# Graph layer 3: the last 11 of 49 destination tiles by gathered rows and one-hot products

**Profile.** How to read it: one execution, slowest core, us unless ns; L and a number is a source line. 1 busy time by engine, 2 the same in 40 slices (tenths; PEclk the granted TensorE clock), 3 DMA queues, 4 the chain that set the end, 5 groups by cost and what they waited for, 6 DMA issues and landing times.

```text
span 6568.5 us, 99072 instructions
## 1 busy us (share of the span) xinstructions
PE 4911.4 (75%) x36573; PEld 4064.4 (62%) x36573; DVE 2691.7 (41%) x7772; ACT 1023.8 (16%) x2929; POOL 1522.3 (23%) x1600
## 2 busy tenths in 40 slices
PE   2888477777776244444443649999999999999998
PEld 1555255555554244443443338888888888888887
DVE  5888444444444454554446452222222222222222
ACT  3888311111112100000000320000000000000000
POOL 1000155555553465555552000000000000000000
PEclk9999788888888566666666769999999999999999
DMA  3111211121111232322221024444444444444444
GB/s 115 73 73 74 66 50 51 50 52 50 50 49 30 70 77 67 74 71 71 65 68 40 0 88 148 146 147 152 145 149 146 147 152 147 147 149 145 151 147 147
DMA packets 235594, 629.91 MB, mean 96 GB/s; under 512 B 64193, under 2 KB 129639, under 8 KB 235104
## 3 DMA queue, kind: packets, MB, share of 16 engines
q1 hardware_dynamic: 184688, 520.10, 24.3%
q0 software_dynamic: 50688, 107.11, 6.7%
HBM read 568.80 MB, written 58.59 MB: 96 GB/s over the span
## 4 chain that ended last, share of the span: by engine, by line
PE 60%; DVE 13%; issue 11%; another core or an unknown queue 11%; ACT 3%; SPq 1%; DMA 0%; POOL 0%; DVEq 0%; ACTq 0%; POOLq 0%
PE ps L1385 23%; PE pt L1385 17%; PE ps L1221 6%; PE pt L1422 4%; PE ps L1411 3%; PE ps L1273 3%; DVE E L1743 2%; PE pt L1205 2%; ACT A L855 1%; DVE B L1798 1%; DVE arena L1839 1%; ACT E L1057 1%; DVE C L1529 1%; PE ps L1354 1%
## 5 line engine op out<-in xcount | busy, mean ns | idle before, releaser
L1221 PE MATMUL ps<-E,arena 128*128 128x288 f32 (+7 forms) x3116 | 875.1, 439 | 279.8 <-DVE E L1743 137.4
L723 POOL DMA_INDIRECT arena<-table,src_i x782 | 742.9, 950 | 1207.4 <-DMA table<-A 666.4
L738 POOL DMA_INDIRECT E<-gat_table,src_i x782 | 754.8, 965 | 701.6 <-DVE arena L1839 348.1
L1221 PEld LDWEIGHTS ps<-E,arena 128*128 128x128 f32 x3116 | 561.1, 213 | 532.7 <-issue 328.1
L1385 PE MATMUL ps<-E,arena 128*128 128x256 f16 x6860 | 762.0, 274 | 108.4 <-DVEq L1995 97.2
L1385 PEld LDWEIGHTS ps<-E,arena 128*128 128x128 fp8e4 x6860 | 674.5, 98 | 191.0 <-issue 109.7
L1385 PE MATMUL ps<-A,arena 128*128 128x256 f16 x6860 | 762.1, 274 | 14.0 <-DVE A L2018 14.0
L1385 PEld LDWEIGHTS ps<-A,arena 128*128 128x128 fp8e4 x6860 | 674.5, 98 | 96.6 <-issue 15.2
L1743 DVE SCALAR_TENSOR_TENSOR E<-arena,pt 128x512 f32<-128x512 bf16 x782 | 531.9, 742 | 174.3 <-remote 91.4
L1273 PE MATMUL ps<-arena,B 128*128 128x144 f32 x2332 | 538.9, 385 | 53.3 <-issue 49.3
L1385 PE MATMUL pt<-E,arena 128*128 128x256 f16 x5145 | 567.4, 273 | 0.0
(11 more groups left out here) (305 smaller groups left out, 4139.7 us busy)
## 6 DMA issues: line engine op xcount, KB each, us to landing
arena<-adj SPq DMA_DIRECT2D x497, 784.0 KB, 4.3
adj<-E SPq DMA_DIRECT2D x49, 784.0 KB, 3.3
O<-dst_rows SPq DMA_DIRECT2D x112, 224.0 KB
arena<-table,src_i POOLq DMA_INDIRECT x782
E<-gat_table,src_i POOLq DMA_INDIRECT x782
E<-in_etype SPq DMA_DIRECT2D x781, 16.0 KB
weight_e<-tile_flags SPq DMA_DIRECT2D x216, 32.0 KB
rel_i<-tile_flags SPq DMA_DIRECT2D x216, 32.0 KB
```

The costliest lines, as they stand in the source:

```text
L723: pool.indirect_dma_start(out=rows_ring[:, k % RING, :], out_offset=None, in_=table, in_offset=bass.IndirectOffsetOnAxis(ap=src_i[:, k:k + ...
L738: pool.indirect_dma_start(out=att_rows[:, b % 3 * AB + at, :], out_offset=None, in_=gat_table, in_offset=bass.IndirectOffsetOnAxis(ap=src_ ...
L1221: mm = pe.matmul(ps[m % 4][:, (lo - WD * m) * BASES:(hi - WD * m) * BASES], rows_ring[:, k % RING, :], m_ring[:, k % MS, lo - first_dst(k) ...
```

**Old kernel.**

- time, median of 3: 6594.84 us (6592.92 to 6595.23)
- profiled execution: its time, its span: 6570.28 us, 6568.5 us
- mean granted TensorE clock: 0.861
- PE busy: 4911.4 us, 75%
- DVE, ACT, POOL busy: 2691.7, 1023.8, 1522.3 us
- last stage (4300 to 4600 us): PE busy: 297.21 of 300 us, clock 0.99
- same stretch: DVE, ACT, POOL busy: 72.25, 17.00, 0 us
- same stretch: share of DMA engines, traffic: 0.45, 147 GB/s

**Computes.**

```python
def _appnp(x, src, dst, norm, n_nodes):
    h = x
    def step(xk, _):
        msg = norm[:, None] * xk[src]
        agg = jax.ops.segment_sum(msg, dst, num_segments=n_nodes)
        return ((1.0 - ALPHA) * agg + ALPHA * h, None)
    xK, _ = jax.lax.scan(step, x, None, length=K)        # K = 10
    return xK
# src, dst: the edges and one loop for each node; norm = deg_inv_sqrt[src] * deg_inv_sqrt[dst]
h = jnp.maximum(_layernorm(x, axis=-1), 0.0)
x = x + jax.nn.relu(_appnp(h, src, dst, norm, n))
```

**Patch.** Of the 49 destination tiles of a step, 38 stay dense. The last 11 are made from their edges: 178 tiles of 128 sorted edges. For each edge tile GpSimd gathers the 128 source rows (512 bytes each: both fp16 halves) from DRAM, VectorE makes a one-hot matrix of the destinations (128x256, fp16), and one product for each destination tile that the edge tile touches adds the rows up. The edge products stand in TensorE's order between the dense tiles, about 4.7 edge tiles behind each dense one. For this SyncE stores every split tile to DRAM, and the gathers of a step begin when all 49 tiles of the step before have landed; a store of the whole table precedes the first step. Gathered rows have a ring of 5 groups of 4 tiles. The adjacency ring has six slots instead of seven, six PSUM banks serve the dense tiles and two the others, the loops of a step are written out, and the first dense tile of a step takes its source tiles in the order in which they are finished, waiting for the last ones one after the other (`LATE`).

```diff
-ADJ_SLOTS = 7
+ADJ_SLOTS = 6
+POOLED = 11
+DENSE = NT - POOLED
+EG, ERING, EHOT = 4, 5, 4
...
+        edge_first = near_first[DENSE]
+        EDGE_TILES = TILES - edge_first
+        EGROUPS = (EDGE_TILES + EG - 1) // EG
+        step_plan, done_order = [], []
+        for j in range(DENSE):
+            step_plan.append(("dense", j))
+            done_order.append(j)
+            upto = EDGE_TILES if j == DENSE - 1 else j * EDGE_TILES // DENSE
+            for x in range(sum(kind == "edge" for kind, _ in step_plan), upto):
+                step_plan.append(("edge", x))
+                for i in range(DENSE, NT):
+                    if near_last[i] == edge_first + x:
+                        done_order.append(i)
+        place = {i: p for p, i in enumerate(done_order)}
+        LATE = {0: NT - 8, NT - 8: NT - 4, NT - 4: NT - 2, NT - 2: NT - 1, NT - 1: NT}
...
 # SyncE
+                    sp.wait_ge(sem("lower"), NT)
+                    sp.dma_start(table_v, nodes(E)).then_inc(sem("y_out0"), 16)
...
+                            def keep_tile(p):
+                                sp.wait_ge(sem("lower"), pairs * (2 * NT) + (half * NT + NT + p + 1))
+                                settle(sp)
+                                sp.dma_start(to_v[:, done_order[p], :], new[:, done_order[p], :]
+                                             ).then_inc(sem(f"y_out{1 - half}"), 16)
+                            for p, i in enumerate(done_order):
+                                if i < DENSE:
+                                    sp.wait_ge(sem("multiplied"), pairs * (2 * NT) + (half * NT + p + 1))
+                                    settle(sp)
+                                    u = i % ADJ_SLOTS
+                                    load_adj(u, i + ADJ_SLOTS if i + ADJ_SLOTS < DENSE else u)
+                                if p:
+                                    keep_tile(p - 1)
+                            keep_tile(NT - 1)
...
 # GpSimd
+                    with pool.Fori(0, STEPS // 2) as pairs:
+                        for half in range(2):
+                            pool.wait_ge(sem(f"y_out{half}"), pairs * (16 * NT) + (16 * NT if half else 16))
+                            settle(pool)
+                            for g in range(EGROUPS):
+                                pool.wait_ge(sem("edge_used"), pairs * (2 * EGROUPS) + (half * EGROUPS + g + 1))
+                                settle(pool)
+                                for k in range(group_size(g)):
+                                    tile = edge_first + g * EG + k
+                                    pool.indirect_dma_start(
+                                        out=y_rows[:, g % ERING, k, :], out_offset=None, in_=(table, x_spill)[half],
+                                        in_offset=bass.IndirectOffsetOnAxis(ap=src_i[:, tile:tile + 1], axis=0)
+                                    ).then_inc(y_in[g % ERING], 16)
...
 # TensorE
-                            pe.wait_ge(sem("lower"), pairs * (2 * NT) + (half + 1) * NT)
-                            settle(pe)
...
+                            for kind, x in step_plan:
+                                if kind == "dense":
...
+                                    for p, i in enumerate(done_order):
+                                        if x == 0 and p in LATE:
+                                            pe.wait_ge(sem("lower"), pairs * (2 * NT) + (before + LATE[p]))
+                                            settle(pe)
+                                        mm = pe.matmul(bank_of(x)[:, 0:2 * D], adj_ring[:, u, i * P:(i + 1) * P],
+                                                       y[:, i, :], start=(p == 0), stop=(p == NT - 1))
...
+                                    continue
+                                g, k, tile = x // EG, x % EG, edge_first + x
+                                if k == 0:
+                                    # waits: the rows of group g have landed (y_in), its one-hots are made
...
+                                of = [i for i in near(tile) if i >= DENSE]
+                                for i in of:
...
+                                    mm = pe.matmul(bank_of(i)[:, 0:2 * D], step_hot[g % EHOT][:, k, i % 2 * P:(i % 2 + 1) * P],
+                                                   y_rows[:, g % ERING, k, :].bitcast(F16),
...
+                                if k == group_size(g) - 1 and tile < TILES - 1:
+                                    mm.then_inc(sem("edge_used"), 1)
...
 # VectorE
+                            def edge_hots(g):
+                                back = 0 if g == 0 else g - EHOT if g < EHOT else g - EHOT + 1
+                                dve.wait_ge(sem("edge_used"), pairs * (2 * EGROUPS) + (half * EGROUPS + ERING + back))
+                                for k in range(group_size(g)):
+                                    at = edge_first + g * EG + k
+                                    a = dve.tensor_scalar(step_hot[g % EHOT][:, k, :], iota_y, dst_f[:, at:at + 1], UNIT,
+                                                          ALU.is_equal, MUL)
+                                a.then_inc(sem("edge_hot_made"), 1)
+                            for p, tile in enumerate(done_order):
+                                for g in hot_at.get(p, ()):
+                                    edge_hots(g)
```

More of the change, by code:

```diff
@@ L38 @@
 WL2 = D + 2 * HEADS
-ADJ_SLOTS = 7
+ADJ_SLOTS = 6
+POOLED = 11
+DENSE = NT - POOLED
+EG, ERING, EHOT = 4, 5, 4
+AS_KEPT_FIRST = 4
 ADJ_PITCH = 1 << 13
@@ L89, in build @@
                       "coef_made": "scaled", "adj_in0": "hist_ready", "adj_in1": "hist_used", "adj_in2": "hist_zero", "adj_in3": "hist_started",
-                      "adj_in4": "table0", "adj_in5": "y_stored", "adj_in6": "nodes3", "part_done": "step_link",
+                      "adj_in4": "table0", "adj_in5": "y_stored", "y_out0": "spilled", "y_out1": "gat_back", "edge_used": "as_kept", "edge_hot_made": "x_free", "part_done": "step_link",
                       "flags_in0": "reloaded0", "flags_in1": "reloaded1", "dst_row_in0": "reloaded2",
@@ L228, in build @@
         d_rows16 = C[0:PARTS, 2 * AH * P:2 * AH * P + AH * P // 2].bitcast(BF16)
+        y_rows = arena[:, ADJ_SLOTS * NP // 4:ADJ_SLOTS * NP // 4 + EG * ERING * D].rearrange("p (g k f) -> p g k f", k=EG, f=D)
         ones, iota_f = Dw[:, MARK:MARK + P], Dw[:, MARK + P:MARK + 2 * P]
@@ L251, in build @@
         w_gat, w1, w2, b1 = sb("w_gat", [P, D]), sb("w1", [P, FF]), sb("w2", [P, 4, D]), sb("b1", [P, 4])
+        step_hot = [v.bitcast(F16).rearrange("p (k d) -> p k d", d=2 * P) for v in (
+            rows.rearrange("p k f -> p (k f)")[:, 0:EG * P], rows.rearrange("p k f -> p (k f)")[:, EG * P:2 * EG * P],
+            rel_i[:, 0:EG * P], weight_e[:, 0:EG * P])]
+        iota_y = w_gat[:, :].bitcast(BF16)
         bn_st, bn = sb("bn_st", [P, 14, 6]), sb("bn", [P, 4])
@@ L276, in build, with group_size, group_place @@
                 after_tile[k].setdefault(min(last_tile[2 * i + 1] + late, TILES), []).append(i)
+        edge_first = near_first[DENSE]
[13 more added lines that the diff above has]
+        LATE = {0: NT - 8, NT - 8: NT - 4, NT - 4: NT - 2, NT - 2: NT - 1, NT - 1: NT}
+        def group_size(g):
+            return min(EG, EDGE_TILES - g * EG)
+        def group_place(g):
+            seen = 0
+            for kind, x in step_plan:
+                if kind == "edge" and x == g * EG:
+                    return seen
+                seen += kind == "dense" or any(near_last[i] == edge_first + x for i in range(DENSE, NT))
+        hot_at = {}
+        for g in range(EGROUPS):
+            hot_at.setdefault(max(0, group_place(g) - 2), []).append(g)
+        adj_loads = [len(range(u, DENSE, ADJ_SLOTS)) for u in range(ADJ_SLOTS)]
+        row_loads = [16 * sum(group_size(g) for g in range(r, EGROUPS, ERING)) for r in range(ERING)]
         ps = [ctx.enter_context(nc.psum_tensor(f"ps{k}", [P, 512], F32)) for k in range(4)]
@@ L288, in by_tile_head, with bank_of @@
             return v.rearrange("p (h t) -> p t h", t=AT)[:, 1:AB + 1, :]
+        step_banks = [ps[0][:, :], ps[1][:, :], ps[2][:, :], ps[3][:, :], pt[0][:, 0:512], pt[0][:, 512:1024]]
+        edge_banks = [pt[1][:, 0:512], pt[1][:, 512:1024]]
+        def bank_of(i):
+            return step_banks[i % ADJ_SLOTS] if i < DENSE else edge_banks[i % 2]
         def batch_rows(b, k, n):
@@ L304, in build @@
         CREDIT_SUM, CREDIT_EV = SLOTS * GT, 4
+        y_in = [node_part[k] for k in range(4)] + [sem("first_in0")]
+        y_in_before = [16 * sum(min(CB, TILES - q * CB) for q in range(r, BATCHES, RGROUPS)) for r in range(4)] \
+            + [16 * len(range(0, ABATCHES, 3))]
         def settle(eng):
@@ L537, in after_l2 @@
                         load_adj(u, u)
[L538 to L541, removed]
-                                settle(sp)
[L543 to L547, removed]
+                    sp.wait_ge(sem("lower"), NT)
```

(105 more changed lines are left out.)

**Predicted.** TensorE bounds the steps before; after, GpSimd's gathers form a second chain, about 240 us a step. Saving 25 us a step, 250 in ten, gave 6595 - 250 + 15 = 6360 us, 8 times in 10 between 6305 and 6470 us.

**Outcome.** Change in run time: +5.3%.

The changed kernel takes 6932.81 us, median of 8 (6917.68 to 6957.8), where the kernel before takes 6588.73 us on the same chip: 1.053 times as long, 95% interval 1.0509 to 1.055. The forecast was 6360 us, faster. The profiled execution took 6984.08 us, 0.7% above the median.

What follows compares the result with a forecast made beforehand.

Steps and rivals of the forecast that it cites:

- the price of a product: TensorE in the ten steps: 0.109 us each, back to back, from 147 products in 16.06 us.
- 2112 products of a step at 0.109 us, 231 us: TensorE in a step: 38 x 49 dense products and about 250 for edge tiles, at the old price.
- TensorE alone give 34: Each step: 34 us saved if only TensorE counted, by fewer products and most of the 2.8 us turn.
- GpSimd as a second chain of 240 us a step: GpSimd's gathers, waits, first wait and last landing: about 240 us a step, so 25 us saved.
- a gather every 1.25 us: GpSimd unhindered: 0.95 us of work and 0.30 us of issue, so 178 gathers take 223 us.
- the first rows in use: Turn of a step: first gathered group there some 14 us after the last product, after splits and store.
- the store of the whole table: Before the first step: a wait of about 10 us, like the 3136 KB that took 13.5 us.
- Gathers slowed to 1.6 us by the other traffic: GpSimd beside adjacency loads and stores: 300 us a step, kernel ends about 6945 us; slower given 0.08.
- the sum 6595 - 250 + 15: Whole kernel: 250 us saved in ten steps and 15 us added make 6360 us.

**Why the prediction was wrong.**

The cause: while GpSimd issues gathers (indirect DMAs of 128 rows) one behind the other, TensorE gets its instructions, from the seventh or eighth gather on, only at intervals of 0.70 us and multiples of it. Gathers added to the kernel before, which no engine waits for, made it 1.356 times as long (8895 us); without its gathers the changed kernel takes 6255 us instead of 6933. By what means the gathers do this, no run shows.

The step that failed is the price of a product: the 0.109 us that it takes while GpSimd is idle was used beside the gathers as well. TensorE's chain and GpSimd's were worked out apart, as if they met only at semaphores, and what gathers cost TensorE was put at nothing. Point by point:

- 2112 products of a step at 0.109 us, 231 us. The count held: 2810 products less in ten steps are 2120 in each. Without the gathers they cost that price, and the kernel was 0.0475 of 6564 us faster, 31 us a step, where the prediction had TensorE alone give 34. Beside the gathers they do not: in the 301 us of the step from 4841 us, 82% of the chain of waits are products, 247 us where 2120 x 0.109 are 231, since a product that comes alone stands there with 0.27 us, or with 0.37 us at the lower clock of 1.2 GHz; 15% are "issue", 46 us, in which TensorE waited for nothing that the profile shows; the rest is mostly the turn and the first wait for gathered rows.
- GpSimd as a second chain of 240 us a step. The terms that could be read came out: a gather every 1.25 us, 178 in a row issued in 222 us (223 forecast), the first rows in use 12.8 us behind the last dense product (14 forecast), the store of the whole table 13.8 us (13.5 in the row read, about 10 booked). But the chain never ran by itself: in the step from 4841 us GpSimd waited 54 us for TensorE's edge products, so the 240 us were not measured.
- Gathers slowed to 1.6 us by the other traffic, and 6945 us, as the way to the other side. The time came close by chance, the mechanism was another: a gather still took 0.95 us and followed 0.30 us behind the one before it in its group, and GpSimd lost its time waiting for TensorE to free the ring.
- Beside adjacency loads the DMA engines were not the limit: with as many rows brought by ScalarE's DMA queue they were 62% busy, and the time was 1.0006 of before.
- In the sum 6595 - 250 + 15 only about 10 of the 15 us have a term, the store of the whole table; it changes nothing here.

Written-out code was my first explanation, and wrong: with TensorE's loop written out alone, the kernel took 0.9996 of before. The Trainium skill ("Runtime: NRT & Kernel Launch", Instruction fetch mechanics) has it that the sequencer streams its code in 16 KiB pages and that this is mostly hidden. The runs agree: 24 pages, 0.39 MB, in 300 us, and TensorE busy in 297.43 of them.

The kernel before could have raised the question. In its earlier stage with gathers (1000 to 1200 us), TensorE's weight loads waited 112 times for "issue" in 200 us, up to 5.7 us; in 300 us of the steps (4300 to 4600 us) they did so once, for 3.0 us at the turn of a step. The waits view of the earlier stage (engine, line, what it waited for: us, times, longest us):

```profile
PEld ps L1221 <- issue: 37.6, 112, 5.7
```

These waits alone prove nothing, since that code also waits in other ways; but the duration of a product was taken from a stretch in which GpSimd does nothing, and used for one in which it is busy for more than half of the time (164 of 300 us).

**What to carry to other kernels.**

A duration that was read where an engine stands idle holds only there: before new work is put on that engine, look for a stretch in which both already run, and try the new load alone, beside the old kernel and with nobody waiting for it; here that run took 8895 us instead of 6564. As timed here, long runs of GpSimd gathers are not free for a TensorE that lives from many short products: break them up with pauses, gather less, or move what can be moved to a hardware DMA queue. Pauses alone would hardly have saved this change: at 1.40 us for each, 178 gathers and the 13 us until the first rows are in use make 262 us of a step that took 265 before (my estimate from the measured figures; not tried). And where idle time is put down to "issue", compare its stretches with what every other engine does at that moment.

**What the runs showed of the hardware.**

- Gathers at 1.25 us each starve TensorE from the seventh or eighth in a row on, to 95 products in 241 us (2161 in 238 us otherwise), and for up to 27 us behind the last. In fours with pauses of about 1.8 us, they left it at full speed (58 products in 6 us at 4886 us). The clock goes with it: 0.51 in the starved 241 us, 0.99 behind them.
- Starved instructions stand 0.70 us or a multiple of it apart, and gathers that meet them can be 1.40 us apart instead of 1.25. It looks as if both took turns at one thing that needs 0.70 us each time. What that is, no run here shows; it is neither the DMA engines' time (20% busy in the starved 241 us, and idle in 12 us of the tail, in which TensorE got 5 products) nor the fetching of code (the loop was held, and no page was fetched from 4900 to 5500 us).
- The Trainium skill ("SBUF — State Buffer", Who interferes with whom) says that "DMA never contends with a compute engine" and that "PE and ACT never wait on anyone". It speaks of the ports of SBUF. For rows that ScalarE's DMA queue brought, the runs agree (1.0006 of before). For rows that GpSimd gathered, TensorE did wait (1.356); no run shows that this happens at those ports, so the sentences are not refuted, but they can't be read as a promise that gathers leave TensorE alone.
- Every timed run here comes with a span and a granted clock of its own, so it carried the records of a profile. Whether the starving is as strong without them stays open, and writing these records is an untested candidate for what is worked off behind the last gather.
